# Moving 64 tiles of the FFN's first product into attention, with attention's sums kept in halves over three banks

## What was changed

62 tiles of the first product's first two halves are computed during attention, one in each block, from group 38 on: 16 matmuls are spread over 12 groups (two in each of the first four), in bank 7, evicted by ScalarE and stored in HBM (`h1_h`). Two more tiles are computed right after attention's groups. The tiles are loaded back during the projection, where ScalarE applies the gelu. The input of these tiles, the first four blocks of 128 prepared rows, is now prepared in the first stage (`PAFTER`). The sums of a block are kept in halves of two query tiles, which take turns in three banks; the second half's matmuls run three groups behind the first's, each half is divided by itself, and `keep` adds the value bias. The exponentials have eight buffers instead of six. Quantization is cut into three parts, reads and writes its chunk in another order (the host lays the weights out to match), and moves: 81 chunks run in attention's blocks (`block_parts`), the last two after it. The projection is evicted by ScalarE with the output bias alone, through four buffers; the residual is loaded and added in the last epilogue. The FFN starts with the second product of the first 512 tokens (`D_ORDER`).

```diff
+NPA = 4
+PAFTER = {}
+_tiles = [n for n, (what, i) in enumerate(ORDER) if what == "T" and 5 <= i < 16]
+_evs = [n for n, (what, i) in enumerate(ORDER) if what == "E" and n > _tiles[-1]]
+for _k, _n in enumerate(_tiles + _evs[0:4 * NPA - len(_tiles)]):
+    PAFTER[_n] = _k
...
+def block_parts(gq):
+    if gq < 50:
+        return (1, 1, 1 + gq % 2)
+    return (1, 1, 3)
+BPARTS = [sum(block_parts(gq)) for gq in range(64)]
+NQP = min(3 * (NQ - QA), sum(BPARTS) // 3 * 3)
+QB = QA + NQP // 3
...
+W0, WLEN, NW = 38, 12, 62
+def weave(gp):
+    if gp < W0:
+        return None
+    w, i = divmod(gp - W0, 16)
+    if w >= NW or i >= WLEN:
+        return None
+    first = i + min(i, 16 - WLEN)
+    return w, range(first, first + (2 if i < 16 - WLEN else 1))
+SKEW = 3
+NPT = 8
+D_ORDER = [("F2", 0), ("F1", 1, 0), ("F1", 1, 1), ("F1", 2, 0), ("F2", 1), ("F1", 2, 1), ("F1", 3, 0), ("F2", 2),
+           ("F1", 3, 1), ("F2", 3)]
+HALVES = [(0, 0), (0, 1)] + [x[1:] for x in D_ORDER if x[0] == "F1"]
...
+    xl0 = at("xl0", [128, KT, 512], BF16, 64)
...
+    pt = at("pt", [128, NPT, 1024], BF16, 100.125)
+    an = at("an", [128, 2, 4, D], BF16, 116.125)
+    h1s = at("h1s", [128, 2, 512], BF16, 118.125)
+    w1b = [at("w1b_a", [128, KT, 128], BF16, 196.25), at("w1b_b", [128, KT, 128], BF16, 200.25),
+           at("w1b_c", [128, KT, 128], BF16, 120.25)]
...
+    def av_half(gq, hf):
+        return psum[:, 4 + (2 * gq + hf) % 3, 0:2 * VW].rearrange("p (j c) -> p j c", c=VW)
+    def at_part(gq):
+        return psum[:, 4 + (2 * gq + 1) % 3, 0:256].bitcast(BF16)
...
+            for w in range(NW):
+                g.wait_ge(sem("s_w"), w + 1)
+                g.dma_start(h1_h[w], h1s[:, w % 2, :]).then_inc(sem(f"h1_st{w % 2}"), 16)
+                if w == 50:
+                    g.wait_ge(sem("v_prep"), 16)
+                    load_wo(0)
+            g.wait_ge(sem("t_wx"), 2)
+            g.wait_ge(sem("xlq_st"), 16 * 16)
             load_wo(1)
...
+            for kt in range(KT):
+                sy.dma_start(xl0[:, kt, :], xlq_h[0:512, kt * 128:(kt + 1) * 128],
+                             transpose=True).then_inc(sem("xl0_ld"), 16)
+            sy.wait_ge(sem("v_rope"), NQK)
+            sy.wait_ge(sem("v_cn"), 1)
+            load_w1b(0)
+            load_w1b(1)
+            load_w1b(2)
...
+            def load_g(hf, k):
+                n = min(8, NW - 32 * hf - 8 * k)
+                sy.dma_start(gsl[hf][:, 8 * k:8 * k + n, :],
+                             h1_h[32 * hf + 8 * k:32 * hf + 8 * k + n].rearrange("j p t -> p j t")
+                             ).then_inc(sem(f"g_ld{hf}{k}"), 16)
...
+            sy.wait_ge(sem("t_wx"), 2)
+            sy.wait_ge(sem("t_p1"), 1024)
+            for p in range(2):
+                sy.wait_ge(sem(f"h1_st{p}"), 16 * (NW // 2))
+            for k in range(4):
+                load_g(0, k)
+            sy.wait_ge(sem("t_at"), 64)
+            for k in range(4):
+                load_g(1, k)
+            sy.wait_ge(sem("q_st"), q_stored(32))
+            load_w2(0)
+            for c in range(QB, NQ):
+                after_q(c)
+            sy.wait_ge(sem("q_st"), q_stored(63))
+            load_w2(1)
+            load_w2(2)
+            sy.wait_ge(sem("t_c"), 64)
+            for p in range(4):
+                sy.wait_ge(sem(f"ac_st{p}"), 16 * 16)
+            load_w2(3)
...
+            def sums(gv, hf):
+                gq, h, i = gv // 16, gv // 64, gv % 16
+                out = av_half(gq, hf)
+                for k in range(2):
+                    kc = 2 * i + k
+                    for j in range(2):
+                        col = k * 512 + (2 * hf + j) * 128
+                        mm = t.matmul(out[:, j, 0:D + 1], pt[:, gv % NPT, col:col + 128],
+                                      vhs[h % 2][:, kc, 0:D + 1],
+                                      start=(kc == 0 and j == 0), stop=(kc == 31 and j == 1))
+                mm.then_inc(sem(f"t_p{hf}"), 1)
...
+                gv = gp - 2
+                if 0 <= gv < 1024:
                     if gv % 64 == 0:
-                        t.wait_ge(sem(f"v_ld{h % 2}"), 16 * (h // 2 + 1))
-                    if i == 0 and gq >= 2:
-                        t.wait_ge(sem("v_av"), gq - 1)
+                        t.wait_ge(sem(f"v_ld{gv // 64 % 2}"), 16 * (gv // 128 + 1))
+                    if gv % 16 == 0 and gv >= 32:
+                        t.wait_ge(sem("v_av"), gv // 16 - 1)
                     t.wait_ge(sem("s_p"), gv + 1)
...
+                    sums(gv, 0)
+                gv = gp - 2 - SKEW
+                if 0 <= gv < 1024:
+                    if gv % 16 == 0 and gv >= 16:
+                        t.wait_ge(sem("v_n0"), gv // 16)
+                    sums(gv, 1)
+                if gp % 16 == 7 and 16 <= gp < 1024:
+                    back(gp // 16 - 1)
+                if weave(gp) is not None:
+                    w, steps = weave(gp)
+                    for kt in steps:
+                        if kt == 0:
+                            if w == 0:
+                                t.wait_ge(sem("xl0_ld"), 256)
+                            else:
+                                t.wait_ge(sem("s_w"), w)
+                            t.wait_ge(sem(f"w1b_ld{w % 3}"), 16 * (w // 3 + 1))
+                        mm = t.matmul(bk(7), w1b[w % 3][:, kt, :], xl0[:, kt, :], start=(kt == 0), stop=(kt == KT - 1))
+                    if kt == KT - 1:
+                        mm.then_inc(sem("t_w"), 1)
+            t.wait_ge(sem("s_w"), NW)
+            f1_plain(NW + 1, 7)
...
+                elif n >= 6:
+                    t.wait_ge(sem("s_c"), n - 5)
+                for kt in range(KT):
+                    mm = t.matmul(bk(RING[(n + 2) % 8]), w[:, kt, e4 * 128:(e4 + 1) * 128],
+                                  av[:, kt, tb * 512:(tb + 1) * 512],
+                                  start=(kt == 0), stop=(kt == KT - 1))
+                mm.then_inc(sem("t_c"), 1)
+                if n == 0:
+                    back(63)
...
+            def evict_woven(w):
+                sc.wait_ge(sem("t_w"), w + 1)
+                if w >= 2:
+                    sc.wait_ge(sem(f"h1_st{w % 2}"), 16 * (w // 2))
+                sc.activation(h1s[:, w % 2, :], bk(7), AF.Identity, bias=b1_s[:, w:w + 1]).then_inc(sem("s_w"), 1)
...
+                if gp >= NPT:
+                    sc.wait_ge(sem("t_p1"), gp - NPT + 1)
+                sc.activation(pt[:, gp % NPT, :], psum[:, 2 * (gp % 2):2 * (gp % 2) + 2, :].rearrange("p a b -> p (a b)"),
                               AF.Exp, bias=cneg[:, h:h + 1], scale=INVSQ).then_inc(sem("s_p"), 1)
+                if gp >= W0 and (gp - W0) % 16 == WLEN - 1 and done < NW:
+                    evict_woven(done)
+                    done += 1
+            while done < NW:
+                evict_woven(done)
+                done += 1
...
+            def gelu_back(k):
+                hf, j = divmod(2 * k, 32)
+                if j + 32 * hf < NW:
+                    sc.wait_ge(sem(f"g_ld{hf}{j // 8}"), 16)
+                gs = gsl[hf][:, j:j + 2, :].rearrange("p a t -> p (a t)")
+                sc.activation(gs, gs, AF.Gelu_apprx_tanh).then_inc(sem("s_g"), 1)
+            for w in (NW, NW + 1):
+                sc.wait_ge(sem("t_wx"), w - NW + 1)
+                sc.activation(gsl[1][:, w - 32, :], bk(RING[w - NW]), AF.Identity,
+                              bias=b1_s[:, w:w + 1]).then_inc(sem("s_c"), 1)
+            k = 0
             for n in range(64):
                 wu, tb, e4 = n // 16, (n // 4) % 4, n % 4
...
+                et = wu * 4 + e4
+                sc.wait_ge(sem("t_c"), n + 1)
+                if n >= 4:
+                    sc.wait_ge(sem(f"ac_st{n % 4}"), 16 * (n // 4))
+                sc.activation(acs[:, n % 4, :], bk(RING[(n + 2) % 8]), AF.Identity,
+                              bias=bo_s[:, et:et + 1]).then_inc(sem("s_c"), 1)
+                sc.wait_ge(sem("s_c"), n + 3)
+                sc.dma_start(acc_h[et, :, tb * 512:(tb + 1) * 512],
+                             acs[:, n % 4, :]).then_inc(sem(f"ac_st{n % 4}"), 16)
+                if n >= 7 and k < 32:
+                    gelu_back(k)
+                    k += 1
...
+            def quant(c, part):
                 k = c % 2
                 x = qin[:, k, :]
-                x3 = x.rearrange("p (j o) -> p j o", o=64)
-                if c < QB + 2:
+                x8 = qin[:, k, 0:512].bitcast(I8)
+                if part == 0:
                     v.wait_ge(sem(f"q_ld{k}"), 16 * (c // 2 + 1))
+                    mark(v.tensor_reduce(qam[:], x.rearrange("p (o j) -> p o j", j=32), AX.X, ALU.max,
+                                         apply_absolute_value=True))
+                    mine()
+                    mark(v.tensor_single_scalar(qsc[:].bitcast(I32), qam[:].bitcast(I32), EXPMASK, ALU.bitwise_and))
+                    mine()
```

(136 more changed lines are left out.)

438 lines of the change are left out of this document (191 added, 247 removed).

## What the kernel has to compute

```python
xn = layernorm(x)                                        # x: (4, 4096, 2048)
x = x + attention(xn, Wq, bq, Wk, bk, Wv, bv, Wo, bo) + ffn(xn, ln_w, ln_b, W1, b1, W2, b2)

def attention(x, ...):                                   # 16 heads of 128
    q, k, v = heads(x @ Wq.T + bq), heads(x @ Wk.T + bk), heads(x @ Wv.T + bv)
    q = q * cos + rotate_half(q) * sin
    k = k * cos + rotate_half(k) * sin
    attn = softmax(einsum('bhqd,bhkd->bhqk', q, k) * 128 ** -0.5)
    return (attn @ v) @ Wo.T + bo

def ffn(inputs, ...):
    x = residual = bf16_round(inputs)
    h = bf16_round(layernorm(x) * ln_w + ln_b)
    h = bf16_round(mx_quant(h) @ mx_quant(W1).T + b1)    # W1: (8192, 2048)
    h = bf16_round(gelu_tanh(h))
    h = bf16_round(mx_quant(h) @ mx_quant(W2).T + b2)    # W2: (2048, 8192)
    return bf16_round(residual + h)
# mx_quant: int8 with one power-of-two scale for each 32 values of the contraction axis
```

## The kernel as it stood

| | before |
|---|---|
| median time of 3 runs | 4833.91 us (4800.25 to 5256.48) |
| span of the profiled execution | 4772.0 us (cores 4751.1 to 4772.0) |
| granted clock, core 4 | 0.955 |
| TensorE, VectorE, ScalarE busy | 89%, 56%, 36% |
| 1800 to 2200 us (attention): TensorE, VectorE, ScalarE busy | 384.6, 313.8, 398.8 us |
| 2700 to 2800 us (projection): TensorE, VectorE busy; clock | 66.4, 53.7 us; 0.86 |
| 3000 to 3100 us (first product): TensorE busy; clock | 99.5 us; 1.00 |

### Its profile

One profiled execution on the slowest core, in us unless ns is written; L12 is line 12 of the kernel. 1 busy time (PEld: TensorE's weight loads), 2 busy tenths in 40 slices (PEclk: granted clock), 3 DMA queues, 4 the chain that ended last, 5 costly groups with the idle time before them and its releaser, 6 DMA issues.

```text
span 4772.0 us, 69682 instructions; the slowest of 8 cores (4751.1 to 4772.0 us)
## 1 busy us (share of the span) xinstructions
PE 4242.7 (89%) x25288; PEld 2160.0 (45%) x25792; DVE 2687.1 (56%) x2992; ACT 1717.4 (36%) x1900; POOL 429.3 (9%) x547
## 2 busy tenths in 40 slices
PE   3797898699796999999997766997999999999998
PEld 2343343344343666666664323443444444444444
DVE  3365777577777878787875556696204510450050
ACT  3413111221113999999994001331013102310300
POOL 0030333112210000000000000000100010001010
PEclk8898999899898999999999888998999999999999
DMA  8536343564467434443436667665654565456454
GB/s 223 173 96 166 82 101 94 145 160 120 127 162 203 152 115 130 143 143 135 150 107 164 181 173 222 215 224 182 201 182 151 180 202 171 152 189 208 156 175 153
DMA packets 238681, 764.46 MB, mean 160 GB/s; under 512 B 55200, under 2 KB 104432, under 8 KB 193040
## 3 DMA queue, kind: packets, MB, share of 16 engines
q1 hardware_dynamic: 141376, 541.38, 35.5%
q0 software_dynamic: 34960, 142.83, 12.6%
q10 hardware_dynamic: 62016, 75.77, 4.7%
HBM read 635.94 MB, written 168.04 MB: 168 GB/s over the span
## 4 chain that ended last, share of the span: by engine, by line
PE 45%; ACT 20%; DVE 14%; DMA 11%; issue 6%; SPq 2%; ACTq 1%; POOL 0%; DVEq 0%; POOLq 0%
ACT pt L880 18%; PE psum L780 17%; PE psum L764 13%; PE psum L651 10%; DMA acc_h<-acs 4%; PE psum L648 3%; DVE qam L984 3%; DMA qin<-w1h 2%; DVE qin L995 2%; SPq L553 2%; DVE pam L1175 2%; DMA xb_a<-xs 1%; DMA xn_h<-xnb 1%; DVE qout L1005 1%; DVE t L1029 1%
## 5 line engine op out<-in xcount | busy, mean ns | idle before, releaser
L880 ACT ACTIVATE pt<-psum,cneg 128x1024 bf16<-128x1024 f32 x1024 | 1036.2, 1112 | 45.9 <-PE psum L676 43.2
L780 PE MATMUL psum<-g,w2t 128*128 128x512 bf16 x4013 | 885.0, 380 | 49.5 <-DMA w2t<-w2q 35.9
L780 PEld LDWEIGHTS psum<-g,w2t 128*128 128x128 bf16 x4096 | 401.7, 98 | 532.5 <-issue 52.6
L906 ACT ACTIVATE g<-psum,b_s 128x512 bf16<-128x512 f32 x256 | 175.6, 687 | 947.1 <-PE psum L764 579.3
L1175 DVE TENSOR_REDUCE pam<-g 128x128 bf16<-128x4096 bf16 x32 | 228.7, 7148 | 462.3 <-ACT g L914 462.3
L984 DVE TENSOR_REDUCE qam<-qin 128x64 f32<-128x2048 f32 x128 | 468.8, 3662 | 32.6 <-DMA qin<-w2h 16.4
L764 PE MATMUL psum<-xlt_a,w1t 128*128 128x512 bf16 x2008 | 442.3, 380 | 27.3 <-DMA w1t<-w1q 25.2
L764 PE MATMUL psum<-xlt_b,w1t 128*128 128x512 bf16 x2008 | 440.6, 379 | 2.1
L1197 DVE TENSOR_TENSOR fo<-xft,h 128x512 bf16<-128x512 bf16 x64 | 27.2, 424 | 602.8 <-ACT h L922 602.8
L806 ACT ACTIVATE sq<-stage 128x512 bf16<-128x512 bf16 x192 | 120.9, 630 | 676.1 <-POOL stage L358 676.1
L922 ACT ACTIVATE h<-psum,b_s 128x512 bf16<-128x512 f32 x64 | 44.0, 687 | 885.8 <-PE psum L780 885.8
(11 more groups left out here) (122 smaller groups left out, 4149.4 us busy)
## 6 DMA issues: line engine op xcount, KB each, us to landing
w1t<-w1q SPq DMA_DIRECT2D x256, 512.0 KB, 3.7
w2t<-w2q SPq DMA_DIRECT2D x128, 1024.0 KB, 6.5
qin<-w1h SPq DMA_DIRECT2D x64, 1024.0 KB, 9.4
qin<-w2h SPq DMA_DIRECT2D x34, 1024.0 KB, 6.9
w1q<-qout SPq DMA_DIRECT2D x64, 512.0 KB
qin<-w2h POOLq DMA_DIRECT2D x30, 1024.0 KB, 10.3
v_h<-stage ACTq DMA_DIRECT2D x32, 520.0 KB, 7.8
k_t<-stage ACTq DMA_DIRECT2D x32, 512.0 KB, 2.9
```

Source lines behind the costliest of these rows:

```text
L780: mm = t.matmul(bk(RING[n % 8]), w2t[:, m % 4, k, :], gsl[GSLOT[(tb, a)]][:, k, :], start=(a == 0 and k == 0), stop=(a == 1 and k == 31))
L880: sc.activation(pt[:, gp % 6, :], psum[:, 2 * (gp % 2):2 * (gp % 2) + 2, :].rearrange("p a b -> p (a b)"), AF.Exp, bias=cneg[:, h:h + 1], ...
L906: sc.activation(g1[:, pr, f % 2, :], bk(RING[n % 8]), AF.Identity, bias=b1_s[:, ot:ot + 1]).then_inc(sem("s_e1"), 1)
```

## Expected

From attention's end to the second product, waits bind the kernel, not matmuls. Span 4772 - 353 saved there + 128 lost in attention = 4547 us; with runs 30 to 60 above span, 4590 us, between 4490 and 4690.

## Measured

The kernel now needs 4.8% less time.

The changed kernel takes 0.9515 of the time of the kernel before (95% interval 0.9388 to 0.9641). The profiled execution took 4564.35 us with a span of 4562.8 us on its slowest core, against 4772.0 us before. In some executions, of either kernel, the cores of one or both dies run at a lower clock and take up to 590 us more; the medians hold such executions (4741.85 us after), so kernels are compared here by the others.

What follows compares the result with a forecast made beforehand.

Steps and rivals of the forecast that it cites:

- The step on what bounds the kernel: End of attention to second product: waits bind, not matmuls; projection takes 397 us for 224, awaiting evictions, store buffers and quantization.
- The step that put 732 us down to 379: End of attention to second product: 224 projection + 15 start + 30 loads + 110 moved third half, so 353 us saved.
- The 30 us for loads: Projection after the change: 30 us added because woven tiles, their reload and Wo share the DMA.
- The step on attention's price: Attention: woven matmuls and ScalarE's evictions lengthen a block from 16.3 to 18.3 us, 64 x 2.0 = 128 us lost.
- its own 17 us of VectorE work in a block: Attention: VectorE has some 17 us of quantization, preparation and sums per block, just under TensorE's 17.6.
- What was let cancel: Earlier preparation of four row blocks against cheaper contiguous reductions of quantization: taken to cancel, no net time.
- The allowance of 30 to 60 us between span and time: Whole kernel: runs lie 30 to 60 us above the span, so a 4547 us span becomes 4590 us.
- The rival: Attention: VectorE's longer blocks hold three sum banks, 24 us a block, 490 lost, about 4950 us; chance of slower 0.02.

## Review

### Why the prediction was right in its total and wrong in its terms

The main cause of the measured outcome: of the 209 us of span gained, 155 come from the woven tiles (the 62 tiles of the FFN's first product whose matmuls are spread over attention), and 54 from all the other parts together. With the weaving alone undone the changed kernel took 4717.7 us of span, against 4562.8 with it and 4772.0 before. This split holds for the woven tiles on top of the other parts. On the kernel before, where VectorE held nothing up in attention behind its start, the same tiles would by the numbers below gain about 224 - 167 = 57 us, an estimate; that was not run.

**Why weaving paid 155 us.** It took two halves of the first product out of the last stage. In the run without it the stage from the first FFN tile to the second product took 334 us with three halves, and the stage behind the second product was 110 us shorter, since the third half lay in front of it: 224 us saved by the weaving. It saved 12 more in the projection, whose last tile there was followed by a wait of 11.7 us for W1. It cost 81 us in attention (1277 us against 1196). 224 + 12 - 81 = 155. The cost is small because attention without woven tiles had become slow anyway: the other parts had given VectorE 81 chunks there instead of 51, and divisions in halves that are due sooner. Without woven tiles TensorE waited 140 us for divisions, 57 of them at attention's start (where it stood for 63 with woven tiles and for 36 in the kernel before) and 83 behind it. With 15 of 16 woven matmuls taken away attention was just as long (1195 us of exponentials, against 1194 without any woven tile and 1080 before).

The Trainium skill, page "Perfetto Trace Analysis", section "Optimization Strategy", says that where the most contended engine changes over a kernel's stages, interleaving those stages may help. This case agrees: ScalarE's exponentials set attention before, TensorE set the FFN, and moving TensorE's work over was worth 155 us.

**Why the other parts paid only 54.** Against the kernel before, the run without weaving lost 18 us ahead of attention and 114 in it, and gained 121 in the projection, 54 in the three halves behind it and 11 after that. Moving 12 chunks of quantization from the projection into attention, alone in the kernel before, gained 83 us, more than all these parts together.

**The step on what bounds the kernel** said that the projection waits for evictions, which wait for two store buffers and for quantization. It held. In the kernel before, four store buffers alone brought the projection from 354 to 269 us, and moving 12 of its 14 quantizations into attention alone brought it to 271. They are in series: on VectorE's timeline there, evictions wait some 8 us for a store, then a quantization of 9 us stands in front of the next two, which find their stores landed, and the two after those wait again.

```profile
2707.71 50.19 ACTq L887 DMA_DIRECT2D acc_h<-acs  x11
```

```profile
2716.56 1.62 DVE L1163 SCALAR_TENSOR_TENSOR acs<-psum,boe,xtt 128x512 f32<-128x512 f32 x2 [8.27 <-DMA acc_h<-acs]
2718.10 3.64 DVE L984 TENSOR_REDUCE qam<-qin 128x64 f32<-128x2048 f32 x1
...
2727.35 1.41 DVE L1163 SCALAR_TENSOR_TENSOR acs<-psum,boe,xtt 128x512 f32<-128x512 f32 x2
2736.93 0.75 DVE L1163 SCALAR_TENSOR_TENSOR acs<-psum,boe,xtt 128x512 f32<-128x512 f32 x1 [8.17 <-DMA acc_h<-acs]
```

Eleven stores are issued from 2707.71 to 2757.90 us, one in 5.0 us (one in 5.5 over the whole projection), where TensorE needs 3.5. Without the residual the projection took 309 us. In the changed kernel the number of buffers no longer matters: with two instead of four it took 4562.78 and 4567.64 us, as with four; a store then lands in 2.1 us, against 2.7 with four and 7.4 in the kernel before. The 133 us that the projection lost before are 97 us of waits for evictions and 32 us by which its matmuls took longer at a lower clock: TensorE was busy there for 254 us at a granted clock of 0.86, and for 222 us in the changed kernel at 1.00.

**The step that put 732 us down to 379** saved too little; measured are 742 us from the end of attention's exponentials to the second product before, 230 after, and 99 more behind it, so 413 saved and not 353. The 60 us are the sum of five terms. The 30 us for loads did not come: the whole projection had TensorE busy for 222 of 222 us. The third half cost 99 us and not 110, the stretch before had 10 us more than was read, the start took 9 us, two leftover tiles, instead of 15, and the projection itself 221 instead of 224: one matmul takes 217.56/1008 = 0.216 us in the chain after, and the 0.219 came from 49 records in 10.74 us, where the pieces of the chain begin 10.79 us apart, time for 50. The prediction also took the projection to end at 2960 us, and so to take 397. It ended at 2914; the chain's later entry was the first product's second start, after a wait of 25.2 us for W1. That did not change the sum, since both stages were counted together.

**The step on attention's price** took 18.3 us for a block against 16.3, 128 us in all. Measured are 18.8 against 16.1, so 62 x 2.7 = 167 us, and 195 with the start of attention and the two leftover tiles. The mechanism was right: TensorE is the limit where tiles are woven in, ScalarE in the four other groups. Too small was the price of a block. The groups with two woven matmuls take 1.32 us, those with one 1.11, and they can't be averaged with the four at ScalarE's pace, as scores have only two pairs of banks to run ahead in. ScalarE's eviction (0.69 us) adds 0.6 to a block that has no slack for it. The prediction also put ScalarE at 1.03 us a group, from 4.12 us for four exponentials; these overlap, and one starts every 1.005 us. What it left out is that its own 17 us of VectorE work in a block is more than ScalarE's 16.1, so that the other parts alone would lengthen attention: they did, to some 17.8 us a block ((1194 - 57)/64).

**What was let cancel** lost 18 us on the slowest core ahead of attention, and some 20 at its start. The contiguous order made quantization's reduction faster (3.67 to 2.28 us) but its last step slower (2.29 to 3.88 us), so a chunk costs 0.2 us more and not less. At attention's start VectorE waits for its next rows, whose load stands behind sixteen transposed loads in the same queue, and then for the store of a quantized chunk, which was issued behind them too, at 1569.67 us (SyncE's and VectorE's timeline of the changed kernel):

```profile
1538.70 24.17 SPq L601 DMA_TRANSPOSE xl<-xlq_h  x16
...
1564.70 0.32 SPq L596 DMA_DIRECT2D xp<-xn_h  x1
```

```profile
1573.42 2.47 DVE L1205 BATCH_NORM_STATS2 bst<-xp 128x6 f32<-128x512 bf16 x4 [18.32 <-DMA xp<-xn_h]
...
1590.19 3.83 DVE L1146 TENSOR_TENSOR qout<-qin,qsc 128x2048 bf16<-128x2048 int8 x1 [11.04 <-DMA w1q<-qout]
```

TensorE stands still there twice, 63.0 us in all, where the kernel before stood once, for 36.0. That another order of these loads would give the 27 us back was not tried.

**The sum.** The span came to 4562.8 us where 4547 was forecast: 60 us too little saved behind attention and some 77 too little lost ahead of it and in it nearly cancel. That the total came out 16 us from the forecast is luck. The allowance of 30 to 60 us between span and time was wrong: the profiled execution took 4564.35 us, 1.6 above its span, and the fastest of the kernel before 4774.91, 3 above the span of 4772.0. It had been read from three slower executions. The rival, VectorE holding the sum banks so that a block takes 24 us, did not happen; without woven tiles a weak form of it does, at some 17.8 us a block.

**What stays open.** VectorE's limit in attention (1194 us) has several parts that no run separates. In the run without woven tiles VectorE was busy for 1057 of the 1190 us from 1500 to 2690 us, so it was not full. 43 us of the rest are waits for stores and loads of chunks (32.5 us) and for rows to prepare (10.5 us). How much the 81 chunks cost, how much the divisions in halves that are due sooner, and how much those transfers, was not tried. With 63 chunks in attention and nothing else changed, the kernel before had no loss there (1077 us).

### What to carry to other kernels

A stage that waits for one engine can take another engine's work, but price it by group: groups with added work run at the added engine's pace, groups without it at the old one's, and the two don't average out through a buffer of two. The price of an addition is what it adds beyond the next limit, so look at what a third engine would allow without it: here 155 us came out of a move that looked like 224 saved for 167 lost.

When evictions, stores and other work stand in series on one engine, cure one of them first and measure: more buffers or moving the quantization each recovered 83 to 85 of the 133 us, and the moved quantization alone, a change of a few constants, brought the kernel before to 0.9806 of its time (0.9764 to 0.9848).

### What the runs showed of the hardware that was not expected

- A store of 256 KB lands in 2.1 to 2.7 us in the changed kernel's projection, 7.4 before, 5.3 with the quantization moved, 5.8 without the residual's loads, and 11.1 with four buffers and both of these still there. So a store's time depends on what else is in flight, its own queue's stores and other queues' transfers; no run parts the two kinds fully. The Trainium skill, page "DMA: Bandwidth & Descriptors", section "Issuing engines are not separate DMA queues", says that transfers issued by different engines run on the same 16 DMA engines and interleave with each other; these numbers agree.
- A product over 2,048 int8 elements read 32 bytes apart took 3.88 us on VectorE, read in order 2.29; a reduction over 2,048 float32 elements read 256 bytes apart took 3.67 us, read in order 2.28. The Trainium skill, page "SBUF — State Buffer", section "Specifications (TRN2)", says that SBUF has 16-byte cachelines and that each crossing to a new line pays a penalty. Both pairs agree.
- TensorE's granted clock was 0.86 over the projection in which it waited for 97 of 354 us, and 1.00 over the same work without gaps. With 34 to 36 us of waits it was 0.94 (four buffers, or the quantization moved), with 62 us 0.92 (no residual).
